# Graph attention with its scores turned: keys stationary, exponentials used as they stand, and a split before each shift

**Trace summary.** One profiled execution on the slowest core, in us unless ns is written; L12 is line 12 of the kernel. 1 busy time (PEld: TensorE's weight loads), 2 busy tenths in 40 slices (PEclk: granted clock), 3 DMA queues, 4 the chain that ended last, 5 costly groups with the idle time before them and its releaser, 6 DMA issues.

```text
span 730.6 us, 13229 instructions
## 1 busy us (share of the span) xinstructions
PE 718.5 (98%) x3978; PEld 611.8 (84%) x3978; DVE 482.6 (66%) x1111; ACT 337.1 (46%) x785; POOL 324.7 (44%) x346
## 2 busy tenths in 40 slices
PE   9999999999999999999999999999999999999995
PEld 7888888888888888888888888888777787789985
DVE  3867777777776654655755764763777758876366
ACT  5666565665656455375375375461233422212111
POOL 0157676676766316454455445474665000004200
PEclk9999999999999999999999999999999999999999
DMA  7132424324242201632232232146772322210012
GB/s 273 33 142 103 158 87 146 113 99 160 86 145 85 94 36 59 156 122 84 75 133 81 72 118 99 72 93 139 171 202 76 93 65 59 73 44 2 1 50 68
DMA packets 63139, 72.39 MB, mean 99 GB/s; under 512 B 36336, under 2 KB 56432, under 8 KB 58992
## 3 DMA queue, kind: packets, MB, share of 16 engines
q1 hardware_dynamic: 63088, 71.78, 31.7%
HBM read 46.60 MB, written 16.78 MB: 87 GB/s over the span
## 4 chain that ended last, share of the span: by engine, by line
PE 93%; DVE 2%; ACT 1%; issue 1%; SPq 1%; DMA 1%; POOL 1%; DVEq 0%; POOLq 0%; ACTq 0%
PE scores L1912 39%; PE ob L1912 29%; PE tb L1912 11%; PE tb L2095 7%; PE xb L1912 3%; PE tb L2039 1%; SPq L477 1%; PE tb L1931 1%; DMA self_term_scratch<-rst 0%; PE xb L2120 0%; PE xb L1959 0%; POOL adjr L648 0%; DMA xres<-features_scratch 0%; PE scores L2396 0%; PE xb L2396 0%
## 5 line engine op out<-in xcount | busy, mean ns | idle before, releaser
L671 POOL TENSOR_TENSOR prob<-prob,arow 128x512 f32<-128x512 f32 x128 | 191.8, 1520 | 144.5 <-ACT prob L875 144.4
L1912 PE MATMUL ob<-val,stationary 128*128 128x512 f32 x960 | 186.7, 345 | 0.0
L1912 PEld LDWEIGHTS ob<-val,stationary 128*128 128x128 f32 x960 | 146.7, 189 | 18.4
L1222 DVE TENSOR_TENSOR stationary<-tb,stationary 128x512 fp32r<-128x512 f32 x128 | 85.4, 687 | 57.6 <-ACT stationary L776 56.4
L1912 PE MATMUL scores<-wst_h,whs_h 128*128 128x512 f32 x256 | 102.7, 401 | 0.0
L1912 PE MATMUL scores<-wst_h,whs_l 128*128 128x512 f32 x256 | 100.0, 390 | 0.0
L1912 PE MATMUL scores<-wst_l,whs_h 128*128 128x512 f32 x256 | 99.8, 390 | 0.0
L1319 DVE TENSOR_REDUCE row_values<-scores 128x1 f32<-128x512 f32 x128 | 85.8, 682 | 13.5 <-PE scores L1912 12.0
L776 ACT ACTIVATE stationary<-tb 128x512 fp32r<-128x512 f32 x128 | 72.9, 595 | 42.4 <-PE tb L2095 40.9
L875 ACT ACTIVATE prob<-scores,row_values 128x512 f32<-128x512 f32 x128 | 86.8, 689 | 11.4 <-DVE row_values L1326 11.4
L2095 PE MATMUL tb<-ident,prob 128*128 128x128 f32 x512 | 71.7, 272 | 0.0
(11 more groups left out here) (227 smaller groups left out, 1188.2 us busy)
## 6 DMA issues: line engine op xcount, KB each, us to landing
arow<-in_adj SPq DMA_DIRECT2D x32, 1024.0 KB, 5.2
adjacency_halves<-arow SPq DMA_DIRECT2D x16, 512.0 KB, 3.0
features_scratch<-xs SPq DMA_DIRECT2D x32, 128.0 KB, 1.9
xres<-features_scratch SPq DMA_DIRECT2D x32, 128.0 KB, 2.2
keep<-in_x SPq DMA_DIRECT2D x4, 512.0 KB, 8.0
xres<-in_x SPq DMA_DIRECT2D x16, 128.0 KB, 2.0
self_term_scratch<-rst SPq DMA_DIRECT2D x16, 128.0 KB, 2.0
rin<-self_term_scratch SPq DMA_DIRECT2D x16, 128.0 KB, 2.2
```

The costliest lines, as they stand in the source:

```text
L671: nc.gpsimd.tensor_tensor(prob[u][:, cs], prob[u][:, cs], arow[u][:, cs], ALU.mult).then_inc(g.msk.sem, 1)
L1222: return nc.vector.tensor_tensor(dst, v, h.bitcast(F32), ALU.subtract)
L1912: return nc.tensor.matmul(o, l, r, start=start, stop=stop)
```

**Timings so far.**

| | before |
|---|---|
| time, median of 3 (lowest to highest) | 730.42 us (730.18 to 730.87) |
| span of the profiled execution | 730.6 us |
| PE (TensorE matmul) busy | 718.5 us, 98% |
| DVE (VectorE) busy | 482.6 us, 66% |
| ACT (ScalarE) busy | 337.1 us, 46% |
| POOL (GpSimd) busy | 324.7 us, 44% |
| granted TensorE clock, mean | 0.998 of full speed |
| last matmuls on the attention's values | in the stretch 480 to 500 us |

**Reference program.**

```python
def _gat_layer(x, W, adj):            # twice; W is 256 x 512
    proj = x @ W
    Wh, Ws = jnp.split(proj, 2, axis=-1)
    scores = Wh @ Ws.T
    a = jax.nn.softmax(scores, axis=-1) * adj
    out = a @ Wh
    out = out + x
    return jax.nn.leaky_relu(out, NEG_SLOPE)

x = _layernorm(x + _L0_gnn_ref(x, adj, W_stack))      # the two attention layers
x = _layernorm(x + _L1_gnn_ref(x, adj, W))            # relu(D^-1/2 (adj + I) D^-1/2 x W)
x = _layernorm(x + _L2_gnn_ref(x, adj, ...))          # relu(adj/deg x Wn' + x Ws' + biases)
x = _layernorm(x + _L3_gnn_ref(x, adj, ...))          # adj (relu(adj (x W1) + b1) W2) + b2
```

**Patch.** The attention is rewritten. Its unit of work is now 256 keys x 512 queries: keys lie on the partitions, queries along the free axis, so that masked exponentials are already the stationary operand of the sum over values, and no turn of them is left. A layer has four groups of 512 queries with eight units each, 64 units in both layers. The product of the two weight halves is formed once, so a layer makes "queries" (that product times the features) and values, and the features themselves are the stationary keys. The mask is loaded turned, in bf16, by DMA. The maximum over a group's keys is kept per query: VectorE takes elementwise maxima of the eight units, TensorE turns the result, VectorE reduces it, and one matmul with ones broadcasts it over the partitions. The sum of exponentials is kept the same way, by VectorE or, for three (first layer) or five (second layer) of eight units, by GpSimd, ahead of the mask, in place.

Scores are made ten units ahead and kept on chip. The exponentials have two buffers, and so have their high and low parts. In step s ScalarE copies the high part of unit s+1 and takes the exponential of unit s+2; VectorE first makes the low part of unit s+1 and then shifts the scores of unit s+2 by the maximum, then adds up unit s+2; GpSimd works unit by unit; TensorE makes the scores of unit s+10 and sums the values of unit s. The graph blocks keep their program, with the widening of the adjacency and a part of the first block's sums placed earlier.

The core of the diff (before's lines of TensorE for one tile, then the new functions of TensorE, ScalarE, VectorE and GpSimd, and last the order in one step on ScalarE, VectorE and TensorE, where `l` is the layer, `PER` 32 units and `LEADS` 10):

```diff
-                def score(b, u, c):
...
-                    exact3(scores[:, cs], [(whs_h[u][:, k, :], whs_l[u][:, k, :], wst_h[:, k, cs], wst_l[:, k, cs])
-                                           for k in range(KT)]).then_inc(g.sc.sem, 1)
-                def turn(b, u, c):
...
-                    for q in range(TPC):
-                        j = c * TPC + q
-                        last = nc.tensor.transpose(tb[c % 2][:, q * P:(q + 1) * P], prob[u][:, j * P:(j + 1) * P],
-                                                   ident[:, :])
-                def attend(b, u, c):
...
-                        mm(bank[:, 0:2 * D], ringh[c][:, qs], val[:, j, :], j == 0, False)
-                        last = mm(bank[:, 0:D], ringl[c][:, qs], val[:, j, 0:D], False, j == NT - 1)
...
+        def score(u):
...
+            for h in range(2):
+                j, i = (2 * p + h) // TPC, (2 * p + h) % TPC
+                at = slice(i * P, (i + 1) * P)
+                last = exact3(wide[WIDE.index(name) % 2][:, h * CH:(h + 1) * CH],
+                              [(rows[:, j, 0, k, at], rows[:, j, 1, k, at], query[:, g, 0, k, :], query[:, g, 1, k, :])
+                               for k in range(KT)])
+            last.then_inc(s_wide, 1)
...
+        def attend(u):
+            l, g, p = unit(u)
+            pe.wait_ge(s_lo, u + 1)
...
+                    mm(dst, ph[u % 2][:, h, at], val[:, j, 0, :], j == 0 and i % 2 == 0, False)
+                    mm(dst, ph[u % 2][:, h, at], val[:, j, 1, :], False, False)
+                    last = mm(dst, pl[u % 2][:, h, at], val[:, j, 0, :], False, j == NT - 1 and i % 2 == 1)
+            last.then_inc(s_att, 1)
...
+        def keep_scores(u):
...
+            copy(sT[u % PAIRS][:, :, :],
+                 wide[WIDE.index(f"S{u}") % 2].rearrange("p (a n) -> p a n", a=2)).then_inc(s_taken, 1)
+        def exp(u):
+            act.wait_ge(s_sub, u + 1)
+            nc.scalar.activation(prob[u % 2][:, :, :], prob[u % 2][:, :, :], ACT.Exp).then_inc(s_exp, 1)
+        def hi(u):
+            act.wait_ge(s_msk, u + 1)
+            ge(act, s_att, u - 1)
...
+            copy(ph[u % 2][:, :, :], prob[u % 2][:, :, :]).then_inc(s_hi, 1)
...
+        def chunk_max(u):
...
+            nc.vector.tensor_tensor(rmax[:, :, :], first[:, :, :], sT[p][:, :, :], ALU.max).then_inc(s_max, 1)
+        def shift(u):
+            dve.wait_ge(s_bc, u // PAIRS + 1)
...
+            ge(dve, s_hi, u - 1)
+            ge(dve, s_lo, u - 1)
+            nc.vector.tensor_tensor(prob[u % 2][:, :, :], sT[u % PAIRS][:, :, :],
+                                    ob0[:, None, :].broadcast_to([P, 2, CH]), ALU.subtract).then_inc(s_sub, 1)
+        def add_up(u):
+            if sum_on_gpsimd(u):
+                return
+            dve.wait_ge(s_exp, u + 1)
...
+            nc.vector.tensor_tensor(rtot[:, :, :], rtot[:, :, :], prob[u % 2][:, :, :], ALU.add).then_inc(s_sumv, 1)
+        def lo(u):
+            dve.wait_ge(s_hi, u + 1)
+            ge(dve, s_att, u - 1)
...
+            rest(pl[u % 2][:, :, :], prob[u % 2][:, :, :], ph[u % 2][:, :, :]).then_inc(s_lo, 1)
...
+        def mask_unit(u):
+            n = u // 2
+            pool.wait_ge(s_piece[n % 3], 16 * (n // 3 + 1))
+            pool.wait_ge(s_exp, u + 1)
+            if sum_on_gpsimd(u):
+                pool.wait_ge(s_sump, units_summed(u, True))
+            else:
+                pool.wait_ge(s_sumv, units_summed(u, False))
+            tiles = slice(2 * (u % 2), 2 * (u % 2) + 2)
+            nc.gpsimd.tensor_tensor(prob[u % 2][:, :, :], prob[u % 2][:, :, :], mask[n % 3][:, tiles, :],
+                                    ALU.mult).then_inc(s_msk, 1)
+        for u in range(UNITS):
+            add_up(u)
+            mask_unit(u)
...
+        for s in range(UNITS):
...
+            if s + 1 < UNITS:
+                hi(s + 1)
+            if s + 2 < UNITS:
+                exp(s + 2)
...
+            if s + LEADS < UNITS:
+                keep_scores(s + LEADS)
...
+        for s in range(UNITS):
...
+            if s + 1 < UNITS and s != PER - 1 and not turn:
+                lo(s + 1)
+            if ahead and not turn:
+                shift(s + 2)
...
+            if ahead and turn:
+                lo(s + 1)
+                shift(s + 2)
+            if ahead:
+                add_up(s + 2)
...
+            elif s + LEADS < UNITS:
+                chunk_max(s + LEADS)
...
+        for s in range(UNITS):
...
+            if not lead and s + LEADS < UNITS:
+                score(s + LEADS)
...
+            attend(s)
```

More of the change, by code:

```diff
@@ L8 @@
 I32 = mybir.dt.int32
+U16 = mybir.dt.uint16
 BF16 = mybir.dt.bfloat16
@@ new lines, with place, nth, same_bank_before @@
+WIDE_SPLIT = tuple(name for name in WIDE if name[0] != "S")
+NARROW = ("s0", "x0", "x1", "x2", "s1", "x3", "x4", "x5", "x6", "s2", "x7", "x8", "x9", "x10", "x11", "s3",
[3 rows of a table added]
+def place(name):
+    second = 2 if name[0] != "s" and int(name[1:]) >= 12 and int(name[1:]) % 2 else 0
+    return second + (name[0] == "p")
+def nth(order, name):
+    return order.index(name) + 1
+def same_bank_before(name):
+    for k in range(NARROW.index(name) - 1, -1, -1):
+        if place(NARROW[k]) // 2 == place(name) // 2:
+            return k + 1
+    return 0
@@ L78, in adjacency_resnet, with sem, sb @@
     out_rows = out.rearrange("(t p) d -> t p d", p=P)
+    xs_dram, rs_dram = scratch
+    xs_rows = xs_dram.rearrange("(t p) d -> t p d", p=P)
+    rs_rows = rs_dram.rearrange("(t p) d -> t p d", p=P)
+    ctx = ExitStack()
+    def sem(name):
+        return ctx.enter_context(nc.semaphore(f"general_{name}"))
+    def sb(name, shape, dt=F32, scope=ctx):
+        return scope.enter_context(nc.sbuf_tensor(f"general_{name}", shape, dt))
+    keep = sb("keep", [P, NT, D])
+    w2h = sb("w2h", [P, KT, 2 * D], F32R)
@@ new lines, in general_program @@
+    zb = [sb(f"zb{u}", [P, D]) for u in range(2)]
+    xres = [sb(f"xres{u}", [P, D]) for u in range(2)]
+    bsum = sb("bsum", [P, D])
+    deg = sb("deg", [P, NT])
+    dinv = sb("dinv", [P, NT])
+    rdeg = sb("rdeg", [P, NT])
+    norms = sb("norm_values", [P, 2, 8])
+    stats = [norms[:, u, 0:6] for u in range(2)]
+    mvt = [norms[:, u, 6:8] for u in range(2)]
+    mv = sb("mv", [P, NT, 2])
+    sd = sb("sd", [P, NT])
+    rstd = sb("rstd", [P, NT])
+    bits = sb("bits", [P, NT])
+    degp = sb("degree_parts", [P, 2, 2])
@@ new lines, in general_program @@
+    lowbits = sb("lowbits", [P, 1])
+    anylow = sb("anylow", [1, 1], I32)
+    const = sb("constants", [P, 3])
+    eps, one, spent = const[:, 0:1], const[:, 1:2], const[:, 2:3]
+    row = sb("row_values", [P, 2, 2 * NCH + 3])
+    mx = [row[:, u, 0:NCH] for u in range(2)]
+    rs = [row[:, u, NCH:2 * NCH] for u in range(2)]
+    nmax = [row[:, u, 2 * NCH:2 * NCH + 1] for u in range(2)]
+    rsum = [row[:, u, 2 * NCH + 1:2 * NCH + 2] for u in range(2)]
+    rinv = [row[:, u, 2 * NCH + 2:2 * NCH + 3] for u in range(2)]
@@ new lines, in general_program @@
+    ob0 = ctx.enter_context(nc.psum_tensor("general_ob0", [P, CH], F32))
+    xb0 = ctx.enter_context(nc.psum_tensor("general_xb0", [P, CH], F32))
+    ob = [ob0, scores[:, 0:CH]]
+    xb = [xb0, scores[:, CH:2 * CH]]
+    jb = [scores[:, 2 * CH:3 * CH], scores[:, 3 * CH:4 * CH]]
+    sums = [ob[0], ob[1], tb[0], tb[1]]
+    BANKS = len(sums)
+    GROUPS = [(0, 4), (4, 8), (8, 12), (12, 14), (14, 16)]
+    fbank = sums + [xb[0]]
+    pbank = jb + [xb[1]]
+    LEAD = [0, 4, 8, 11, 13]
+    finished = xs + xres
@@ new lines, in general_program @@
+    G = [Gat(l) for l in range(LAYERS)]
+    s_dpl = sem("degree_plus_eps")
+    s_dsq = sem("degree_root")
+    s_dinv = sem("degree_inverses")
+    s_spent = sem("exp_table_kept_loaded")
+    s_sd0 = sem("norm0_deviation")
+    s_rstd0 = sem("norm0_inverse")
+    n_new = sem("norm0_rows")
+    n_out = [sem(f"norm0_rows_stored_{u}") for u in range(2)]
+    n_xtr = sem("norm0_transposed")
+    n_xth = sem("norm0_hi")
+    n_xtl = sem("norm0_lo")
+    n_prj = sem("block1_projection")
+    n_ph = sem("norm0_moving_hi")
@@ new lines, in middle, with unrolled, sync, load @@
+    def middle(eng, slot):
+        with eng.Fori(2, NT // 2 - 1) as half:
+            slot(2 * half, 0)
+            slot(2 * half, 1)
+    def unrolled(slot):
+        for b in range(4, NT - 2, 2):
+            slot(b, 0)
+            slot(b, 1)
+    def sync(sp):
+        per_k = "(k p) n -> p k n"
+        for g in range(NCH):
+            sp.dma_start(keep[:, g * TPC:(g + 1) * TPC, :], x_all[:, g * TPC:(g + 1) * TPC, :]).then_inc(s_x[g], 16)
+            if g == 0:
+                sp.dma_start(wg_raw, w_gat[0].rearrange(per_k, p=P)).then_inc(s_wgraw[0], 16)
+        sp.dma_start(arow[0][:, :], adj_rows[0]).then_inc(G[0].adj[0].sem, 16)
+        sp.dma_start(wn_raw, w_neigh.rearrange(per_k, p=P)).then_inc(s_wraw, 16)
+        sp.dma_start(ws_raw, w_self.rearrange(per_k, p=P)).then_inc(s_wraw, 16)
```

(228 more changed lines are left out.)

5058 lines of the change are left out of this document (2978 added, 2080 removed), and 3 rows, old and new, of the table NARROW.

**Forecast.** The prediction took a chain of copy, split, shift, exponential, sum and mask to bound each attention step. Start-up 58, steps 301, join 22, steps 313 and blocks behind 220 sum to 914 us; forecast 910 us, range 835 to 975.

**Outcome.** New time over old: 1.356, so slower.

| | before | after |
|---|---|---|
| time, median | 730.5 us | 990.7 us (989.3 to 992.6, 4 runs) |
| ratio to before | 1 | 1.356, 95% interval 1.354 to 1.358 |
| span of the profiled execution | 730.6 us | 990.0 us |
| TensorE busy | 718.5 us, 98% | 756.0 us, 76% |
| VectorE busy | 482.6 us | 628.6 us, 63% |

The account below looks back on a forecast made before the run.

Parts of the forecast that it names:

- The main cause: Attention steps: the new order on VectorE ties the units into one chain; a step lasts 9.1 or 10.7 us.
- The step's length: Attention: 9.1 us with the sum on VectorE, 10.7 on GpSimd, hence 9.7 us (first layer) and 10.1 (second).
- start-up: Time ahead of the attention's steps, put at 58 us.
- the join between the layers: Between the first layer's 31 steps and the second layer's 31, put at 22 us.
- what follows: The graph blocks behind the attention, their sums unchanged, put at 220 us.
- TensorE hidden: Attention: TensorE's work of about 5.6 us a unit hides inside the longer step.
- the 512 turns: Turns of exponentials on TensorE: their removal saves about 61 us; group maxima and sums give back some 15 us.
- the three ends of the sum: The sum's parts outside the steps: start-up 58 us, join of the layers 22, blocks behind 220.
- The other side: Attention: cheap GpSimd and handovers drop the chain under TensorE's 5.6 us, time about 670 us; chance of faster 0.08.

**Why the prediction was right in its mechanism and wrong in its size.**

**The main cause, foreseen.** The kernel lost 260 us (730.5 to 990.7), some 245 of them ahead of the last matmul on the attention's values (739.6 us, before 494), because the attention's step became one serial relay through ScalarE, VectorE and GpSimd, 9.7 us a unit in the first layer and 10.1 in the second, where TensorE needs 5.6 us. VectorE was ordered to split one unit's probabilities before it shifts the next unit's scores, and the split waits, by way of copy, mask and exponential, for the shift of the step before. Putting the shift ahead of the split, and nothing else, gave back 100 us (from about 992 us on the chip of that run to 891.9). That is shown for these 100 us; that the rest is mostly relay too is read from the timeline: 8.16 us from shift to shift with the sum on VectorE, 10.15 with the sum on GpSimd, each the sum of its six links (shift, exponential, sum, mask, copy, split).

**The step's length, right on average, by luck in part.** The prediction added up start-up (58 us), 31 steps of 9.7 us, the join between the layers (22), 31 steps of 10.1 and what follows (220) to 914 us. Measured are 299.9 and 312.9 us for the steps, which is 9.7 and 10.1 on average. Two errors cancelled. The plain steps, those that do not turn a group's maximum, were put at 9.1 us with the sum on VectorE and 10.7 with the sum on GpSimd, and are mostly 8.2 to 9.0 and 10.1: the 2.8 to 3.0 us that were taken for a GpSimd pass, by doubling a row of half the width, are 2.1 to 3.0 for the mask and 2.4 for the sum. And the step that turns a group's maximum had no price of its own, but takes 12.4 to 15.5 us, since maximum, turn, reduction, diagonal and broadcast follow one another ahead of its shift.

**TensorE hidden, right but for a few steps.** The prediction held that TensorE's 5.6 us a unit hides inside the step. When the kernel kept only a third of the scores' and two thirds of the values' matmuls, the plain steps read from its timeline kept 8.2 and 10.1 us, and the whole took 969.7 us, only 22 less. Removing the 512 turns therefore bought little: TensorE was busy 215 of 300 us in the first layer's steps. Its granted clock, a mean over the two levels, fell to between 0.82 and 0.90 in the stretches of the attention, where TensorE now waits between units, from 1.00 before, where it had no idle time. In most plain steps that costs nothing, as no link there waits for TensorE. In the third step of three groups of the first layer it does cost: 24 value matmuls stand in the chain there and take 4.7 to 5.0 us for 2.87 where TensorE runs without a break, at a granted clock of 0.59 to 0.64, nearer the lower of the two levels (1.2 of 2.4 GHz), after TensorE had stood idle for 6 us; and the lighter kernel makes that step about 1.1 us shorter.

**The failed terms: the three ends of the sum.** The sum had 914 us, the profiled execution 990. Start-up was put at 58 us, and the first shift came at 63.2. The join of the layers, from the last shift of the first layer to the first of the second, was put at 22 us and measured 45.8: TensorE is busy 41.2 us of it, because, as the program has it, the second layer's first group needs scores for all keys, thus all rows of the first layer, and its maximum only then can be turned. Part of this is order again: two products of values and one of queries stand ahead of the maximum's turn or its broadcast in TensorE's program, though the maximum does not need them; what moving them would give no run shows. What follows the last shift was put at 220 us and measured 268: 18 us until the last matmul on the values at 739.6 us, which is the last unit's own relay and was not in the sum, and 250 us behind it, where before has 237 (494 to 730.6 us). So the 220 us were ten less than the 230 that the prediction itself read from before, without a reason given, while TensorE stood idle for 11 of the 40 us from 740 to 780, at a granted clock of 0.87, as the last tiles went through norm, turn and projection. So 5, 24 and 48 us, less 1 us for the steps, make the 76 us that were missing, and put the time 16 us past the upper end of the range, 975 us.

**The other side.** The prediction gave a small chance to about 670 us, if the relay dropped under TensorE's 5.6 us. It did not come near: outside the first step of a group, no step takes less than 8.1 us from shift to shift.

**What to carry to other kernels.**

Where an item passes through several in-order queues, follow one item round the ring and add its links before adding up each engine's work: two buffers overlap nothing if one queue holds the next item's first step behind this item's last. Then look at every queue again after the fix, because the next order can close a new ring: with the shift moved ahead of the split the kernel took 891.9 us, and with the exponential also moved ahead of the copy 965.7. And price the joints (a layer's end, a group's turn, the hand-over to the next stage) by what must wait for the last item, not by a round figure: here they were 77 us too small, with the steps themselves right on average.

**What the runs showed of the hardware.**

VectorE and GpSimd slowed each other here, by who started first. VectorE's elementwise maximum of two arrays of 128 x 1024 in on-chip memory took 1.22 us beside an idle GpSimd (at 37.2 us of the kernel after) and 3.16 us when it started 0.09 us behind GpSimd's mask of 2.16 us (at 262.94 us). With all sums on VectorE, where the maximum was first by 0.25 us (at 226.96 us), it took 1.22 and the mask 2.95. So the 48 maxima in section 5 of the page after have a mean of 2.36 us, where the prediction counted a VectorE pass as 1.22. The Trainium skill, in SBUF — State Buffer, section "Who interferes with whom", says that a VectorE instruction with two inputs in SBUF contends with a GpSimd instruction that reads SBUF, that the shared ports are an exclusive lock, and that issue order decides who blocks. These numbers agree within 0.2 us: if the second waited for the first to end, 3.29 us for the maximum and 3.13 for the mask would follow.

In the step as it was built the slower maximum stays hidden under mask and copy, but a slower mask does not, as the mask is a link of the relay. Of the 64 masks 27 took 2.9 to 3.0 us and 29 took 2.1 to 2.2, which makes some 20 us in all (an estimate from these rows, 27 times 0.75 us). With the exponential moved ahead of the copy the maximum itself stands in the ring, 3.16 us of 9.2.
